# Edge parts in three buffers and stored from SyncE's queue; kept tiles moved as 128 rows

### What does this kernel compute?

```python
def _L0_gnn_ref(x, edge_index, W_tp, weight, bias):
    row, col = (edge_index[0], edge_index[1])
    xr = x[row]
    xc = x[col]
    messages = jnp.einsum('eu,ev,uvw->ew', xr, xc, W_tp)
    out = jnp.zeros((x.shape[0], D), dtype=x.dtype).at[row].add(messages)
    return out @ weight.T + bias

def _L1_gnn_ref(atom_features, bond_features, pair_indices, kernel, bias):
    bond_mats = (bond_features @ kernel + bias).reshape(E, d, d)
    neigh = atom_features[pair_indices[:, 1]]
    msgs = jnp.einsum('eij,ej->ei', bond_mats, neigh)
    aggregated = jax.ops.segment_sum(msgs, pair_indices[:, 0], num_segments=atom_features.shape[0])
    return aggregated
...
x = _layernorm(x + _L0_gnn_ref(x, edge_index, L0_gnn_W_tp, L0_gnn_weight, L0_gnn_bias), axis=-1)
x = _layernorm(x + _L1_gnn_ref(x, edge_attr_16, edge_index_t, L1_gnn_kernel, L1_gnn_bias), axis=-1)
```

### What does the change do?

eparts gets three buffers in place of one. Its store is issued by SyncE, between the store of nodes and the stores of the one-hots, once the block's split is done; GpSimd waits, ahead of a split, for the store three blocks before, in place of the block's own store at the end of each block. The tiles nodes and hoh, and what is kept of them in DRAM, get 128 rows in place of 125; the stores and loads move all 128, and every operation on the engines still works on the first 125. Two memsets on VectorE clear rows 96 to 127 at the start.

```diff
@@ -86,8 +86,8 @@
     dst16_d = nc.dram_tensor("dst16_scratch", [NB, BE], I16, kind="Internal").ap()
     w0_d = nc.dram_tensor("window_scratch", [2, NB], F32, kind="Internal").ap()
     xtab_d = [nc.dram_tensor(f"node_parts{l}", [NP * S + WIN, 2 * C], F16, kind="Internal").ap() for l in range(2)]
-    nodes_d = nc.dram_tensor("nodes_kept", [NB, P, T * 2 * LO * 2 + 2 * T], F16, kind="Internal").ap()
-    hoh_d = nc.dram_tensor("one_hots_kept", [NB, NK, P, HI], F16, kind="Internal").ap()
+    nodes_d = nc.dram_tensor("nodes_kept", [NB, PF, T * 2 * LO * 2 + 2 * T], F16, kind="Internal").ap()
+    hoh_d = nc.dram_tensor("one_hots_kept", [NB, NK, PF, HI], F16, kind="Internal").ap()
     ef_d = nc.dram_tensor("edge_parts", [R, E], BF16, kind="Internal").ap()
 
     ctx = ExitStack()
@@ -118,14 +118,15 @@
         woh = sb("woh", [WIN, U, BE + PF - P], F16)
 
         NM = T * 2 * LO * 2
-        nodes = sb("nodes", [P, U, NM + 2 * T], F16)
-        lomask = nodes[:, :, 0:NM].rearrange("p u (t l w) -> p u t l w", t=T, w=2)
-        hi8 = nodes[:, :, NM:].bitcast(F32)
+        nodes = sb("nodes", [PF, U, NM + 2 * T], F16)
+        lomask = nodes[0:P, :, 0:NM].rearrange("p u (t l w) -> p u t l w", t=T, w=2)
+        hi8 = nodes[0:P, :, NM:].bitcast(F32)
         srcr = sb("srcr", [P, U, T], I32)
         lor = sb("lor", [P, U, T, 2], I16)
         gparts = sb("gparts", [P, U, T, 2 * C], F16)
         gsum = gparts[:].bitcast(F32)
-        hoh = sb("hoh", [P, NK, CM, HI], F16)
+        hoh_rows = sb("hoh", [PF, NK, CM, HI], F16)
+        hoh = hoh_rows[0:P, :, :, :]
         habs = sb("habs", [P, 3, max(map(max, ACT_TILES)), HI], F32)
         vst = sb("vst", [P, NK, CM, 2, LO * C], F16)
         PROD, HALF = NK * CM * C * C, 3 * CM * C * C // 2
@@ -148,7 +149,7 @@
         kw = sb("kw", [2 * R + 2, 2], F32)
         efr = sb("efr", [P, U, EW], F32)
         er1 = sb("er1", [P, EW], F32)
-        eparts = sb("eparts", [P, 3, EW], BF16)
+        eparts = sb("eparts", [P, U, 3, EW], BF16)
         xn = sb("xn", [NP, S, C], F32)
         y = sb("y", [NP, S, C], F32)
         yd = sb("yd", [NP, S, C], F32)
@@ -379,20 +380,28 @@
                 sp.sem_inc(s_sp_waits, 1)
                 sp.dma_start(nodes_d[bass.ds(b, 1), :, :].rearrange("o p n -> (o p) n"), nodes[:, i, :]
                              ).then_inc(z.nodes_out[i], 16)
+                sp.wait_ge(z.e_split, block_done(n))
+                sp.sem_inc(s_sp_waits, 1)
+                sp.dma_start(
+                    ef_d.rearrange("(k c) e -> k (c e)", k=3).rearrange("k (b p n) -> b p k n", b=NB, p=P)
+                    [bass.ds(b, 1), :, :, :].rearrange("o p k n -> (o p) k n"), eparts[:, i, :, :]
+                    ).then_inc(z.ef_out[i], 16)
                 for k in range(NK):
                     sp.wait_ge(z.hoh_act, chunk_done(n * NK + k))
                     sp.sem_inc(s_sp_waits, 1)
-                    sp.dma_start(hoh_d[bass.ds(b, 1), k, :, :].rearrange("o p n -> (o p) n"), hoh[:, k, 0, :]
+                    sp.dma_start(hoh_d[bass.ds(b, 1), k, :, :].rearrange("o p n -> (o p) n"), hoh_rows[:, k, 0, :]
                                  ).then_inc(z.kept_out[k], 16)
 
             for i in range(U):
                 sp.sem_inc(L[0].nodes_out[i], 16)
+                sp.sem_inc(L[0].ef_out[i], 16)
             for k in range(NK):
                 sp.sem_inc(L[0].kept_out[k], 16)
             over_passes(sp, first0, step0)
             cnt = passes(sp)
             for i in range(U):
                 sp.wait_ge(L[0].nodes_out[i], cnt * (NJ * 16) + 16)
+                sp.wait_ge(L[0].ef_out[i], cnt * (NJ * 16) + 16)
                 sp.sem_inc(s_sp_waits, 1)
             for k in range(NK):
                 sp.wait_ge(L[0].kept_out[k], cnt * (NB * 16) + 16)
@@ -430,7 +439,7 @@
                 for k in range(NK):
                     sp.wait_ge(z.scattered, ring_free(n * NK + k))
                     sp.sem_inc(s_sp_waits, 1)
-                    sp.dma_start(hoh[:, k, 0, :], hoh_d[bass.ds(b, 1), k, :, :].rearrange("o p n -> (o p) n")
+                    sp.dma_start(hoh_rows[:, k, 0, :], hoh_d[bass.ds(b, 1), k, :, :].rearrange("o p n -> (o p) n")
                                  ).then_inc(z.kept_in[k], 16)
                 load_nodes(ahead, n + 2, (i + 2) % U)
 
@@ -518,22 +527,18 @@
             def split_edges(z, b, n, u, i):
 
                 pool.wait_ge(z.ef_in[i], u * 16 + 16)
-                pool.sem_inc(s_pool_waits, 1)
-                nc.gpsimd.tensor_copy(eparts[:, 0, :], efr[:, i, :]).then_inc(z.e_high, 1)
+                pool.wait_ge(z.ef_out[i], u * 16 + 16)
+                pool.sem_inc(s_pool_waits, 1)
+                nc.gpsimd.tensor_copy(eparts[:, i, 0, :], efr[:, i, :]).then_inc(z.e_high, 1)
                 pool.wait_ge(z.e_high, n + 1)
                 pool.sem_inc(s_pool_waits, 1)
-                nc.gpsimd.tensor_tensor(er1[:], efr[:, i, :], eparts[:, 0, :], ALU.subtract).then_inc(z.e_rest, 1)
+                nc.gpsimd.tensor_tensor(er1[:], efr[:, i, :], eparts[:, i, 0, :], ALU.subtract).then_inc(z.e_rest, 1)
                 pool.wait_ge(z.e_rest, n + 1)
                 pool.sem_inc(s_pool_waits, 1)
-                nc.gpsimd.tensor_copy(eparts[:, 1, :], er1[:]).then_inc(z.e_mid, 1)
+                nc.gpsimd.tensor_copy(eparts[:, i, 1, :], er1[:]).then_inc(z.e_mid, 1)
                 pool.wait_ge(z.e_mid, n + 1)
                 pool.sem_inc(s_pool_waits, 1)
-                nc.gpsimd.tensor_tensor(eparts[:, 2, :], er1[:], eparts[:, 1, :], ALU.subtract).then_inc(z.e_split, 1)
-                pool.wait_ge(z.e_split, block_done(n))
-                pool.sem_inc(s_pool_waits, 1)
-                nc.gpsimd.dma_start(
-                    ef_d.rearrange("(k c) e -> k (c e)", k=3).rearrange("k (b p n) -> b p k n", b=NB, p=P)
-                    [bass.ds(b, 1), :, :, :].rearrange("o p k n -> (o p) k n"), eparts[:]).then_inc(z.ef_out[i], 16)
+                nc.gpsimd.tensor_tensor(eparts[:, i, 2, :], er1[:], eparts[:, i, 1, :], ALU.subtract).then_inc(z.e_split, 1)
 
             def one_hot(z, n, i, k):
                 a, t = CHUNKS[k] - 1, START[k] + CHUNKS[k] - 1
@@ -613,10 +618,6 @@
                                 lows(q + 2, (k + 2) % NK, (c + 2) % 3)
                             if k3 in POOL_SUMS and (k + 3 < NK or left):
                                 messages(n3, q + 3, k3)
-                    else:
-
-                        pool.wait_ge(z.ef_out[i], u * 16 + 16)
-                        pool.sem_inc(s_pool_waits, 1)
 
                 n = passes(pool)
                 with pool.Fori(0, n) as r:
@@ -764,6 +765,8 @@
                 dve.wait_ge(s_dv, chain[0])
 
 
+            nc.vector.memset(hoh_rows[96:128, :, 0, :].bitcast(I32), 0)
+            link(nc.vector.memset(nodes[96:128, :, :].bitcast(I32), 0))
             dve.wait_ge(s_dst, 16)
             nc.vector.tensor_reduce(w0s[:, 0:1], dst32, AX.X, ALU.min)
             nc.vector.tensor_reduce(w0s[:, 1:2], dst32, AX.X, ALU.max).then_inc(s_minmax, 1)
```

### What does the profiler show before the change?

The page is one execution under the profiler, slowest core; times in us unless marked ns, Lnnn a source line. Parts: engine busy times, 40 slices in busy tenths (PEclk is TensorE's granted clock), DMA queues, the critical chain, the costliest instruction groups (busy, mean ns, idle before and its releaser), DMA issues.

```text
span 1202.1 us, 28890 instructions
## 1 busy us (share of the span) xinstructions
PE 881.6 (73%) x6672; PEld 509.9 (42%) x6672; DVE 1055.7 (88%) x1733; ACT 808.6 (67%) x1559; POOL 869.4 (72%) x1015
## 2 busy tenths in 40 slices
PE   2567776777877778662678787787877878778785
PEld 2334443344434434331345454454544545444452
DVE  5788888878888888665899999999999999999997
ACT  1656666656666667501678887878878788787885
POOL 2355555566555655600989999999999999999995
PEclk9988888888888888885698888988889888898888
DMA  2554445554554554343344453544544435344451
GB/s 67 155 160 150 150 152 155 170 149 145 158 163 147 158 153 148 96 118 90 82 130 123 113 139 105 136 123 111 139 108 134 128 105 141 105 134 125 109 144 30
DMA packets 109850, 154.67 MB, mean 129 GB/s; under 512 B 24645, under 2 KB 95152, under 8 KB 109784
## 3 DMA queue, kind: packets, MB, share of 16 engines
q1 hardware_dynamic: 102425, 144.30, 42.5%
q0 software_dynamic: 7392, 10.01, 2.9%
HBM read 113.80 MB, written 40.37 MB: 128 GB/s over the span
## 4 chain that ended last, share of the span: by engine, by line
DMA 26%; DVE 22%; issue 19%; POOL 18%; PE 10%; POOLq 2%; DVEq 1%; ACT 1%; SPq 0%; ACTq 0%
DMA edge_parts<-eparts 24%; DVE work L875 7%; PE ps L1042 7%; DVE vst L863 7%; POOL work L552 4%; DVE msg L885 3%; POOL eparts L531 3%; POOL er L525 3%; POOL eparts L522 2%; POOL eighth L575 2%; POOL eparts L528 2%; PE ps L1029 2%; PE ps L1018 1%; DVE yq L970 1%; POOL work L565 1%
## 5 line engine op out<-in xcount | busy, mean ns | idle before, releaser
L1042 PE MATMUL ps<-hoh,vst 125*128 125x392 f16 x3300 | 702.7, 369 | 257.7 <-DVE vst L863 134.1
L1042 PEld LDWEIGHTS ps<-hoh,vst 125*128 125x128 f16 x3300 | 329.4, 107 | 563.5 <-DVE vst L863 160.8
L682 ACT ACTIVATE habs<-iota_hi,nodes 125x392 f32<-125x392 f16 x792 | 452.8, 612 | 4.8 <-DVE nodes L840 3.1
L693 ACT ACTIVATE hoh<-habs 125x784 f16<-125x784 f32 (+2 forms) x462 | 346.3, 750 | 10.0 <-DMA one_hots_kept<-hoh 9.5
L552 POOL TENSOR_TENSOR work<-work 125x512 f32<-125x512 f32 (+1 forms) x231 | 315.0, 1364 | 49.7 <-issue 43.7
L856 DVE TENSOR_SCALAR hoh<-iota_hi,nodes 125x392 f16<-125x392 f16 x561 | 278.8, 529 | 14.3 <-ACT gparts L664 13.2
L875 DVE TENSOR_TENSOR work<-ps,gparts 125x1024 f32<-125x1024 f32 (+1 forms) x231 | 253.4, 1098 | 21.0 <-PE ps L1029 19.9
L863 DVE TENSOR_TENSOR vst<-mpart,nodes 125x1024 f16<-125x1024 f16 (+1 forms) x231 | 222.6, 964 | 1.1 <-POOL mpart L593 1.1
L565 POOL TENSOR_TENSOR work<-work 125x256 f32<-125x256 f32 (+1 forms) x231 | 154.9, 671 | 0.0
L863 DVE TENSOR_TENSOR vst<-gparts,nodes 125x1024 f16<-125x1024 f16 (+1 forms) x231 | 152.1, 658 | 0.0
L522 POOL CAST eparts<-efr 125x400 bf16<-125x400 f32 x33 | 24.4, 738 | 164.4 <-DMA edge_parts<-eparts 146.5
(11 more groups left out here) (107 smaller groups left out, 362.6 us busy)
## 6 DMA issues: line engine op xcount, KB each, us to landing
dstb<-dst_scratch SPq DMA_DIRECT2D x68, 781.2 KB, 7.7
one_hots_kept<-hoh SPq DMA_DIRECT2D x231, 95.7 KB
hoh<-one_hots_kept SPq DMA_DIRECT2D x231, 95.7 KB
est<-edge_parts SPq DMA_DIRECT2D x70, 293.0 KB, 5.7
edge_parts<-eparts POOLq DMA_DIRECT2D x33, 293.0 KB, 8.7
nodes<-nodes_kept SPq DMA_DIRECT2D x35, 207.5 KB
nodes_kept<-nodes SPq DMA_DIRECT2D x33, 207.5 KB
efr<-in_edge_dram SPq DMA_DIRECT2D x33, 195.3 KB
```

Of the source, the lines that this page charges most:

```text
L682: ins = nc.scalar.activation(habs[:, c, a, :], iota_hi[:], ACT.Abs, bias=hi8[:, i, t:t + 1], scale=-1.0)
L693: nc.scalar.activation(hoh[:, k, KEPT[z.l]:KEPT[z.l] + m, :], habs[:, c, 0:m, :], ACT.Relu, bias=1.0, scale=-1.0).then_inc(z.hoh_act, 1)
L1042: ins = nc.tensor.matmul(acc, vst[:, k, a, g, :], hoh[:, k, a, :], start=False, stop=False, skip_group_check=True)
```

### How fast was the old version?

| | before |
|---|---|
| median of 3 runs | 1203.61 us (1197.12 to 1204.94) |
| span of the profiled execution | 1202.1 us |
| PE busy (TensorE) | 881.6 us, 73% |
| DVE busy (VectorE) | 1055.7 us, 88% |
| ACT busy (ScalarE) | 808.6 us, 67% |
| POOL busy (GpSimd) | 869.4 us, 72% |
| moved by DMA | 154.67 MB, 129 GB/s |
| mean granted TensorE clock | 0.855 of full speed |

### What happened to the run time?

Faster: a run takes 8.0% less time than it did.

The changed kernel takes 1106.09 us (median of 4 runs, 1105.16 to 1107.36) against 1200.36 us for the kernel before in the same comparison (1196.64 to 1204.94): a ratio of 0.9198, with a 95% interval of 0.9163 to 0.9234. That is 94 us, 8%, less. Forecast were 1151 us and a range of 1136 to 1180 us: the direction was right, the size too small.

The account below looks back on a forecast made before the run. GpSimd's loop, closed by the landing of edge_parts, was taken to bound the first layer. Saving 1.78 us x 33 blocks, about 59 us, less 6 us, leaves 53 us: 1151 us, range 1136 to 1180 us.

Parts of the forecast that it names:

- GpSimd's loop, closed by the landing of edge_parts: First layer: split, store issue and 8.26 us until edge_parts has landed bound each block, 14.37 us a turn.
- the move to 128 rows: nodes and hoh arriving as 128 rows starts no operation earlier in the second layer; counted as zero.
- the next limit: First layer, once GpSimd no longer waits for its store: VectorE, busy 346.51 us of 410 us, sets the pace.
- VectorE's floor: First layer: 12.07 us of VectorE work a block, taken from its busy time over 28.7 blocks of 14.28 us.
- 0.4 us of waits that stay: First layer: allowance a block for VectorE's remaining idle time, most of its waits for dstb and gparts expected to go.
- 6 us for the start and the end of the layer: First layer: allowance taken off the saving of about 59 us, leaving 53 us.
- nothing for the second layer: Second layer: bound by VectorE, busy 536.58 of 550 us, so a gain of zero.
- nothing for the memsets: Kernel start: the two new memsets lie ahead of a wait for dst, so they cost zero.
- strongest way to the other side: First layer: the store in SyncE's queue delays dstb, blocks stay at 14.3 us or above, time 1212 us.

### Why was the prediction right in its direction and too small?

Forecast were 1151 us, with 1136 to 1180 us as the range, from 1203.61 us; measured were 1106.09 us.

The cause of the outcome is that two limits of nearly the same length, about 14 us a block, lay on top of one another in the first layer, and the change took both away. One is GpSimd's loop: it split the edge attributes, stored them to edge_parts, and began the next split only when the store had landed. The other is the DMAs: by the packets in flight, exactly five in 32% of the time between 60 and 380 us and five or more in 97%, transfers of 125 rows ran on about five of the 16 engines, and these were hardly ever idle. The numbers that show it are those of the parts. Three buffers alone: 1189.45 us, ratio 0.9894. The 128 rows alone: 1183.38 us, ratio 0.986. Both together, with the store still in GpSimd's queue: 1114.12 us, ratio 0.9265, and with the store moved to SyncE's queue, the whole change: 0.9198. Two parts that are worth 1% each give 7% together.

Ratios are those to the kernel before in the same comparison, where it took between 1198.09 and 1202.42 us; their 95% intervals are 0.9866 to 0.9921, 0.982 to 0.9899, 0.9243 to 0.9288 and 0.9163 to 0.9234, in this order. In numbers of a block, each from the first to the last of the 33 first casts of GpSimd's split, divided by 32:

| kernel | first to last cast, us | a block, us | time, us |
|---|---|---|---|
| before | 33.9 to 504.1 | 14.7 | 1200.36 |
| three buffers alone | 35.7 to 481.9 | 13.9 | 1189.45 |
| 128 rows alone | 34.0 to 487.4 | 14.2 | 1183.38 |
| three buffers and SyncE's queue, 125 rows | 33.5 to 549.2 | 16.1 | 1260.13 |
| 128 rows and three buffers, GpSimd's queue | 35.8 to 412.4 | 11.8 | 1114.12 |
| the whole change | 33.0 to 402.6 | 11.55 | 1106.09 |
| the whole change, but one buffer and the wait for it | 33.3 to 401.0 | 11.5 | 1102.61 |

These means hold the layer's start. From the sixth cast on, a block is 14.4 us in the kernel before, 14.3 us with three buffers alone, 13.8 us with 128 rows alone and 11.6 us in the changed kernel: the two limits, each measured with the other one taken away, lie half a microsecond apart.

Point by point:

- The prediction said that GpSimd's loop, closed by the landing of edge_parts, bounds the first layer. That was true but half of it. With the landing and the wait kept and the rows at 128, a block stays at 14.2 us. With the wait gone and the rows at 125, it is 13.9 us with the store in GpSimd's queue and 16.1 us with the store in SyncE's.
- It counted the move to 128 rows as zero, since it looked for an operation of the second layer that would start earlier, and overlooked the stores of the first layer, which move the same rows. This is the step of the mechanism that failed: with three buffers and SyncE's queue but 125 rows, which by that step should have given the whole gain, the kernel took 1260.13 us, 5% more than before. That the direction came out right was luck to that extent: the change happened to hold the part that was counted as nothing. The profile before held the sign of it: of the 24 windows of 2 us between 251 and 299 us, 14 have a DMA share of 0.31 to 0.36, near 5 of 16, and none has in the changed kernel. A mean share of 0.51 over the layer looked like half an idle resource, and a third of it was nearly always in use. How the rows of a transfer are given to engines no trace shows; what they show is the count of packets. With only the rows changed, more than seven packets of the one-hots' stores were in flight in 33% of these stores' time in place of 0.5%, exactly five packets of all kinds in 4% of the time in place of 32%, the median landing of dstb fell from 7.7 to 5.2 us, and about 23% of the time had no packet in flight, where there had been no such moment. The changed kernel still moves efr, srcr and edge_parts as 125 rows; what they would gain was not tried.
- It named VectorE as the next limit, and that held: VectorE is busy in 320.00 of 320 us, and TensorE's wait for GpSimd's one-hots (102.3 us before) is gone.
- It took VectorE's floor as 12.07 us of busy time a block plus 0.4 us of waits that stay, 12.5 us. It is 11.55 us with no wait left. This mis-sized term is what put the time outside the range: 0.95 us a block over 33 blocks is 31 us of the 42 us by which the saving of the first layer, 53 us forecast and 95 us measured, came out too small. Busy time was the wrong measure: part of it was VectorE held up by a GpSimd operation. Between 60 and 380 us of the kernel before a one-hot takes 310 ns on average with none beside it (304 to 320 ns) and up to 1,071 ns beside one. Once GpSimd ran at another moment of the block, the one-hot's mean fell from 495 to 404 ns, though VectorE's subtraction into nodes, now beside GpSimd's, rose from 182 to 673 ns. That busy time holds such a part is shown by a run with GpSimd's split cut to 8 of 400 columns: 9.7 us of VectorE's busy time a block, and 1071.26 us in all.
- It took off 6 us for the start and the end of the layer. There was nothing to take off: 33 blocks at 14.28 us less 33 at 11.55 us are 90 us, the end of the layer came 95.1 us earlier, and so the term was 5 us with the other sign, which makes the other 11 us. At the end some time was lost, as forecast (from the last cast to the layer's end it is 17.7 us in place of 11.3), but the start gained more: the sixth cast came at 89.6 us in place of 116.6, 27 us earlier, where five blocks at the later difference make 14.
- It counted nothing for the second layer, which came out at 675.1 us in place of 677.7, and nothing for the memsets: they run from 2.43 to 4.97 us, ahead of the arrival of dst.
- Its strongest way to the other side, that the store in SyncE's queue crowds dstb and the one-hots, is what happened in the run with three buffers, SyncE's queue and 125 rows: between 60 and 380 us ScalarE waited 140.3 us for the stores of one-hots and VectorE 98.1 us for dstb, and the kernel took 1260.13 us. With 128 rows there is room for the store, and VectorE doesn't wait for dstb at all between 60 and 380 us.

So of the three parts of the change, the three buffers are the one that isn't needed: with one buffer, the store in SyncE's queue and the wait for it kept, the kernel took 1102.61 us, with GpSimd waiting 104.8 us of 320 where VectorE sets the pace. GpSimd must be freed of its software-queue loop in one way, by buffers or by the other queue, and the rows must be 128.

What stays open is why the store lands 8.4 us after its issue in GpSimd's queue even where the DMA engines have idle time, and how much of the 2.2 us between 13.9 and 16.1 us a block, the price of SyncE's queue at 125 rows, goes to the order of transfers in the queue and how much to which engines carry the store. The packets of the two stores differ too, 4,800 bytes in GpSimd's queue and 800 in SyncE's. None of this was tried separately. The trace's records of packets don't name the engine either: that the 125-row transfers ran on the same five is read from the counts and shares above, not seen.

### What carries over to other kernels?

Before you take away a wait, look for a second limit of the same length: one resource that is never idle while the wait goes on. For DMAs a mean share hides it (0.51 here), so look at short windows for a share that stands still (0.31 to 0.36, near 5/16, in 14 of 24 windows here), and try such transfers with 128 rows in place of 125: at 2.4% more bytes in them it took dstb's landing from 7.7 to 5.2 us here. VectorE's busy time was no floor beside GpSimd's work, 11.55 us a block and 9.7 with GpSimd's split cut to 8 columns: compare an instruction's shortest and mean durations, here 302 and 495 ns for the one-hot, and take the shortest as an estimate of what it needs. Two changes that look worthless one by one, at 1% each, can be worth 7% together, and the same queue move that costs 6% beside 125-row transfers (1189.45 to 1260.13 us) gains at most 0.7% beside 128-row ones (1114.12 to 1106.09 us).

### What was not expected of the hardware?

- The same store that is harmless with 128-row neighbours makes the kernel 5% slower (1260.13 us) with 125-row neighbours on its queue, while the mean DMA share falls to 0.44 in the first layer, from 0.51 in the kernel before and 0.65 in the changed one. A lower share of DMA was the mark of a DMA-bound kernel.
- The granted TensorE clock between 60 and 380 us went from 0.86 to 1.00, without any change to TensorE's work.

Four windows of the kernel before show both the clock after an idle stretch and the DMA share that stands still. The columns are the window and its length, the busy us of PE, PEld, DVE, ACT and POOL, the granted clock, the DMA share and GB/s:

```profile
257.00:259.00 2.00, 1.94 (x7) 0.64 (x6) 0.71 (x3) 0.04 (x1) 0.60 (x1) 0.50 0.69 225
...
261.00:263.00 2.00, 2.00 (x35) 1.40 (x33) 2.00 (x6) 1.20 (x2) 1.21 (x2) 1.00 0.33 104
263.00:265.00 2.00, 2.00 (x14) 1.17 (x12) 2.00 (x4) 2.00 (x6) 1.56 (x3) 1.00 0.35 96
265.00:267.00 2.00, 1.66 (x11) 0.78 (x8) 2.00 (x5) 2.00 (x6) 1.09 (x2) 1.00 0.32 87
```

TensorE had been idle for 2.90 us, waiting for GpSimd's one-hot, until 255.76 us; the clock was at 0.50 of full speed between 257 and 259 us and back at 1.00 from 261 us. In the changed kernel the scatter's matmul takes 329 ns on average in place of 372. As VectorE sets the pace there, no part of the measured gain was shown to come from this.
